# Four images through a four-layer network on one core: a new interleave of their steps, with later weight loads

## The diff under test

The string is a new one. `qk_load` of the first layer becomes a step `sides` that stands in the order by itself (letters A to D), and `shift`, which had no work, goes; the first MLP product `fc1` is two steps with one PSUM tile each in place of one step with two. The first layer's weights (segments 2 and 3) are loaded behind the first `rel_load` and not at the start, the third layer's (segments 4 and 5) behind the second `rel_rows` and not at the second image's `qk_load`. `b_proj0` moves into segment 1.

```diff
-    (None, [("rel", 2 * NPOS * 6), ("bv0", C), ("pad_mask", WS + 1)]),
-    (None, [("b_proj0", C), ("w_proj0", 2 * C), ("w_fc1_0", 2 * F)]),
+    (None, [("rel", 2 * NPOS * 6), ("bv0", C), ("pad_mask", WS + 1), ("b_proj0", C)]),
+    (None, [("w_proj0", 2 * C), ("w_fc1_0", 2 * F)]),
...
-    CHAIN += [("rel", 0, 1), ("parts", 0, 1), ("v", 0, 1), ("rel_load", 0, 1), ("qk_load", 0, 1), ("shift", 0, 1),
+    CHAIN += [("rel", 0, 1), ("parts", 0, 1), ("v", 0, 1), ("rel_load", 0, 1),
...
-              ("stats", LN_OF_MLP[_l], 1), ("ln", LN_OF_MLP[_l], 1), ("fc1", _l, 1), ("fc2", _l, 1)]
+              ("stats", LN_OF_MLP[_l], 1), ("ln", LN_OF_MLP[_l], 1), ("fc1", _l, 2), ("fc2", _l, 1)]
...
-    "aaabcabcaacbdabbbdaacababcdaaaaadbacabbabbcbbaaaaaadbbbaabccaaadcbcaacdccabcbbbabcccabbacdbbbadbcccbcddc"
-    "babcddaabbccdcabddcddcabaccdcabcdabcdacbcadadbcddbbccaddbcddadcbddcdacdadcdbbcdabaadccbbabddbaadbbadcaba"
-    "cadadacabbdccacacdacadbbbabbabbccabddadbddbcdccdbdcbcbcdacddccabddcacdddddbddcdcadbdbcdabdcdcdcdcdcbdcbd"
+    "ababaaadbccdbccAcaaaadbcaaaaaaabbBabdadaaaaabbbbbbabbaacCaabccdaadbbbbbbaccccacccbbacbDabbdbbccaccccbaab"
+    "ddddbcbaccaccabdddabccdcbacadbbcdddacddbcadbcacbdbcdcdddcbcbddccaddcbbdadbaacdcaadadbbabdadabaadbbacdba"
+    "aaacdadabcbbbdcccabcdcbdacbbbaddabccbccbcbcabcabcabdddcbdbcddbdcacdddcaddddddcddcadbdcabddccdbcddcdcdcdb"
+    "dacd"
...
-            for n in L0_SEGMENTS:
-                load(n)
...
-                if (stage, k, u) == ("qk_load", 0, 1):
+                if (stage, NTH.get((stage, k, u))) == ("rel_load", 0):
+                    for segment in L0_SEGMENTS:
+                        load(segment)
+                if (stage, NTH.get((stage, k, u))) == ("rel_rows", 1):
                     for segment in L2_SEGMENTS:
                         load(segment)
...
-                if (stage, k) == ("qk_load", 0):
+                if stage == "sides":
...
-                    for m in range(FM):
-                        use = uses[m // 4]
-                        if m % 4 == 0:
-                            for count in inputs(use, *USES["ln", LN_OF_MLP[k], u, 0]):
-                                pe.wait_ge(*count)
+                    for count in inputs(uses[0], *USES["ln", LN_OF_MLP[k], u, 0]):
+                        pe.wait_ge(*count)
+                    for m in range(4 * n, min(4 * n + 4, FM)):
```

More of the change, by code:

```diff
@@ L109 @@
     ("rel", [("w_proj1", 2 * C), ("bv1", C)]),
-    ("b_proj0", [("dft", NT * 2 * MODES), ("fw1", FP * P), ("idft", 3 * N)]),
+    ("w_proj0", [("dft", NT * 2 * MODES), ("fw1", FP * P), ("idft", 3 * N)]),
 ]
@@ L153 @@
 INTERLEAVE = (
-    "aaabcabcaacbdabbbdaacababcdaaaaadbacabbabbcbbaaaaaadbbbaabccaaadcbcaacdccabcbbbabcccabbacdbbbadbcccbcddc"
-    "babcddaabbccdcabddcddcabaccdcabcdabcdacbcadadbcddbbccaddbcddadcbddcdacdadcdbbcdabaadccbbabddbaadbbadcaba"
-    "cadadacabbdccacacdacadbbbabbabbccabddadbddbcdccdbdcbcbcdacddccabddcacdddddbddcdcadbdbcdabdcdcdcdcdcbdcbd"
+    "ababaaadbccdbccAcaaaadbcaaaaaaabbBabdadaaaaabbbbbbabbaacCaabccdaadbbbbbbaccccacccbbacbDabbdbbccaccccbaab"
+    "ddddbcbaccaccabdddabccdcbacadbbcdddacddbcadbcacbdbcdcdddcbcbddccaddcabbdadbaacdcaadadbbabdadabaadbbacdba"
+    "aaacdadabcbbbdcccabcdcbdacbbbaddabccbccbcbcabcabcabdddcbdbcddbdcacdddcaddddddcddcadbdcabddccdbcddcdcdcdb"
+    "dacd"
 )
@@ L162, in order @@
     chains = [iter([(stage, k, u, n) for stage, k, steps in CHAIN for n in range(steps)]) for u in range(B)]
-    return [next(chains["abcd".index(image)]) for image in INTERLEAVE]
+    return [next(chains["abcd".index(image)]) if image in "abcd" else ("sides", 0, "ABCD".index(image), 0) for image in INTERLEAVE]
 ORDER = order()
@@ L173 @@
 ATTENTIONS = [_u for _s, _k, _u, _n in ORDER if (_s, _k) == ("parts", 1)]
-OPERANDS = [_u for _s, _k, _u, _n in ORDER if (_s, _k) == ("qk_load", 0)]
+OPERANDS = [_u for _s, _k, _u, _n in ORDER if _s == "sides"]
 GROUPS = [(_k, _u, ATTN_STEPS[_k][_n][1]) for _s, _k, _u, _n in ORDER if _s == "attn" and ATTN_STEPS[_k][_n][::2] == ("S", 0)]
@@ L189, in psum_uses @@
         kinds = {"ln": "s", "qk": "b", "v": "b", "rel": "bb", "rel_rows": "b", "top": "b", "top_rows": "s",
-                 "mix": "s", "proj": "b", "fc1": "bb", "fc2": "b", "hid": "s", "adapt": "b", "dft": "b",
+                 "mix": "s", "proj": "b", "fc1": "b", "fc2": "b", "hid": "s", "adapt": "b", "dft": "b",
                  "mix1": "b", "mix2": "b", "idft": "b"}.get(stage, "")
@@ L204 @@
 LAST_STEP = {step[0]: step for step in ORDER}
-TOPS = [_u for _s, _k, _u, _n in ORDER if (_s, _k) == ("top_rows", 1)]
+TOPS = [_u for _s, _k, _u, _n in ORDER if (_s, _k, _n) == ("top", 1, TOP_STEPS[1] - 1)]
 LAST_L0 = [_u for _s, _k, _u, _n in ORDER if (_s, _k) == ("fc1", 0)][-1]
@@ L556, in _ @@
                 if (stage, k, u) == ("stats", LN_L1, LAST_L0):
-                    for count in all_filled([USES["fc1", 0, u2, 0][1] for u2 in range(B)]):
+                    for count in all_filled([USES["fc1", 0, u2, 1][0] for u2 in range(B)]):
                         sp.wait_ge(*count)
@@ L767, in _ @@
                     have(pe, f"w_fc1_{k}")
-                    for m in range(FM):
-                        use = uses[m // 4]
-                        if m % 4 == 0:
-                            for count in inputs(use, *USES["ln", LN_OF_MLP[k], u, 0]):
-                                pe.wait_ge(*count)
+                    for count in inputs(uses[0], *USES["ln", LN_OF_MLP[k], u, 0]):
+                        pe.wait_ge(*count)
+                    for m in range(4 * n, min(4 * n + 4, FM)):
                         for kt in range(2):
-                            last = mm(tile(use)[:, m % 4 * N:(m % 4 + 1) * N], w_fc1_all[k][:, kt, m * P:(m + 1) * P],
+                            last = mm(tile(uses[0])[:, m % 4 * N:(m % 4 + 1) * N], w_fc1_all[k][:, kt, m * P:(m + 1) * P],
                                       xt_all[u][:, kt, :], start=kt == 0, stop=kt == 1)
-                        if m % 4 == 3 or m == FM - 1:
-                            last.then_inc(full[use[0]], 1)
+                    last.then_inc(full[uses[0][0]], 1)
                 if stage == "fc2":
                     have(pe, f"w_fc2_{k}")
-                    for count in inputs(uses[0], *USES["fc1", k, u, 0]):
+                    for count in inputs(uses[0], *USES["fc1", k, u, 0], *USES["fc1", k, u, 1]):
                         pe.wait_ge(*count)
@@ L795, in _ @@
                 if stage == "adapt":
-                    pe.wait_ge(hid_step, (NTH[stage, k, u] + 1) * 3)
+                    pe.wait_ge(hid_step, (NTH["hid", 0, u] + 1) * 3)
                     for count in inputs(uses[0]):
@@ L837, in _ @@
                 if stage == "idft":
-                    pe.wait_ge(z_step, (NTH[stage, k, u] + 1) * 3)
+                    pe.wait_ge(z_step, (NTH["mix2", 0, u] + 1) * 3)
                     for count in inputs(uses[0]):
@@ L938, in _ @@
                     have(act, "b_fc1")
[L939 to L943, removed]
+                    act.wait_ge(*filled(uses[0]))
+                    for m in range(4 * n, min(4 * n + 4, FM)):
+                        last = nc.scalar.activation(ft[u][:, m, :], tile(uses[0])[:, m % 4 * N:(m % 4 + 1) * N], ACT.Gelu,
                                                     bias=b_fc1[:, k, m:m + 1])
-                        if m % 4 == 3 or m == FM - 1:
-                            last.then_inc(taken[use[0]], 1)
+                    last.then_inc(taken[uses[0][0]], 1)
                 if stage == "hid":
@@ L1201, in _ @@
                     gp.memset(v[u][:, :, :, HD], 1.0).then_inc(setup_v[u], 1)
-                if stage in ("parts", "fc1"):
+                if stage in ("parts", "fc1") and n == 0:
                     norm, bias = (LN_OF_ATTN, "b_proj") if stage == "parts" else (LN_OF_MLP, "b_fc2_")
```

## The program it belongs to

```python
x = window_attention_with_relative_positions(ln(x)) + x   # windows of 14x14, 12 heads of 16
x = x + fc2(gelu(fc1(ln(x))))                             # 192 -> 768 -> 192
x = x + adapter(ln(x))                                    # 192 -> 12 -> 192
x = x + attention(ln(x)); x = x + mlp(ln(x))              # global attention over 256 tokens, 12 heads
x = x + irfft2(softshrink(block_mlp(rfft2(x))))           # 8 blocks of 24 channels, as products with DFT tables
```

## Where the time went without the edit

| | before |
|---|---|
| time, median of 3 | 370.94 us (370.55 to 371.76) |
| profiled execution | 367.06 us, span 365.2 us |
| mean granted TensorE clock | 0.902 |
| TensorE busy | 319.5 us (87%) |
| VectorE / ScalarE / GpSimd busy | 177.6 / 140.4 / 39.7 us |
| TensorE waits for `q_side<-rel_turned` | 13.4 us in 3 waits |
| TensorE's longest other wait, for VectorE at L1001 | 6.2 us |

### Profiler output for the unedited kernel

One profiled execution on the slowest core, in us unless ns is written; L12 is line 12 of the kernel. 1 busy time (PEld: TensorE's weight loads), 2 busy tenths in 40 slices (PEclk: granted clock), 3 DMA queues, 4 the chain that ended last, 5 costly groups with the idle time before them and its releaser, 6 DMA issues. The chain is left out here.

```text
span 365.2 us, 6348 instructions
## 1 busy us (share of the span) xinstructions
PE 319.5 (87%) x2460; PEld 251.9 (69%) x2460; DVE 177.6 (49%) x439; ACT 140.4 (38%) x255; POOL 39.7 (11%) x87
## 2 busy tenths in 40 slices
PE   1877695799789989899998979798889999999996
PEld 1665574776467768778877757545566877988986
DVE  3522256423434544573664797748954731530125
ACT  3353311042203165326665325165275556244030
POOL 1252000000000210200301031001020000120000
PEclk9999969555855699999999999959999999999999
DMA  8944449200111011000071037810171000000002
GB/s 248 244 153 126 145 136 324 56 2 23 50 49 34 5 42 38 3 2 3 6 206 49 3 99 217 262 47 2 28 205 31 3 1 3 2 23 0 0 2 66
DMA packets 19575, 26.85 MB, mean 74 GB/s; under 512 B 2821, under 2 KB 15889, under 8 KB 19162
## 3 DMA queue, kind: packets, MB, share of 16 engines
q1 hardware_dynamic: 17978, 23.61, 23.3%
q10 hardware_dynamic: 1568, 2.84, 2.1%
HBM read 15.14 MB, written 8.21 MB: 64 GB/s over the span
## 5 line engine op out<-in xcount | busy, mean ns | idle before, releaser
L1083 DVE TENSOR_REDUCE top<-big 98x4 f32<-98x784 f32 (+1 forms) x48 | 51.5, 1094 | 55.5 <-PE big L595 43.3
L920 ACT ACTIVATE probs<-big 98x784 f32<-98x784 f32 (+1 forms) x48 | 43.1, 923 | 55.9 <-PE big L581 44.9
L774 PE MATMUL big<-area,par 128*128 128x256 f32 x192 | 43.0, 381 | 0.6 <-DVE top L1083 0.6
L774 PEld LDWEIGHTS big<-area,par 128*128 128x128 f32 x192 | 35.9, 190 | 7.0 <-issue 2.4
L595 PE MATMUL big<-k_side,q_side 47*98 47x196 f32 x192 | 28.7, 463 | 13.4 <-DMA q_side<-rel_turned 13.4
L595 PEld LDWEIGHTS big<-k_side,q_side 47*98 47x98 f32 x192 | 23.2, 234 | 16.7 <-issue 15.6
L1151 DVE TENSOR_TENSOR x<-big,x 128x384 f32<-128x384 f32 x20 | 11.1, 555 | 44.7 <-PE big L784 33.4
L784 PE MATMUL big<-par,area 128*128 128x192 f32 x192 | 32.8, 327 | 0.1
L1194 POOL TENSOR_TENSOR var<-mv,eps 128x2 f32<-128x2 f32 x20 | 4.1, 205 | 258.8 <-DVE mv L996 258.8
L784 PEld LDWEIGHTS big<-par,area 128*128 128x128 f32 x192 | 31.2, 189 | 0.8 <-issue 0.6
L581 PE MATMUL big<-q_side,k_side 48*98 48x196 f32 x192 | 27.2, 419 | 0.6 <-DMA q_side<-area 0.6
(11 more groups left out here) (119 smaller groups left out, 445.1 us busy)
## 6 DMA issues: line engine op xcount, KB each, us to landing
rel_scratch<-area ACTq DMA_DIRECT2D x4, 660.0 KB, 5.2
qs<-q_parts SPq DMA_DIRECT2D x4, 576.0 KB, 4.8
ks<-k_main SPq DMA_DIRECT2D x4, 384.0 KB, 5.7
par<-packed SPq DMA_DIRECT2D x1, 1440.0 KB, 5.8
q_side<-rel_turned SPq DMA_DIRECT2D x16, 84.0 KB
par<-packed SPq DMA_DIRECT2D x1, 1154.0 KB, 9.4
q_parts<-qk_part SPq DMA_DIRECT2D x4, 288.0 KB, 2.8
par<-packed SPq DMA_DIRECT2D x1, 1056.0 KB, 11.3
```

What stands on the lines that cost most here:

```text
L774: last = mm(tile(use)[:, m % 4 * N:(m % 4 + 1) * N], w_fc1_all[k][:, kt, m * P:(m + 1) * P], xt_all[u][:, kt, :], start=kt == 0, stop=kt == 1)
L920: nc.scalar.activation(probs[nth % 2][0:rows, kt, :, 0:cols], tile(uses[0])[0:rows, :].rearrange("p (j n) -> p j n", j=GH)[:, :, 0:cols], ...
L1083: vec.tensor_reduce(into, src, AX.X, ALU.max, negate=True).then_inc(taken[uses[0][0]], 1)
```

## On the chip

Faster: a run takes 6.7% less time than it did.

The changed kernel takes 345.35 us (median of 4 runs, 344.29 to 348.89), the kernel before 370.75 us beside it: a ratio of 0.933, with a 95% interval of 0.925 to 0.940. In the profiled executions the span falls from 365.2 to 342.4 us, by 22.8 us. TensorE issues the same 2460 matmuls in both; its busy time falls from 319.5 to 302.6 us (16.9 us) and its idle time from 45.7 to 39.8 us (5.9 us). So three quarters of the gain is the same work done faster, at a mean granted clock of 0.955 after 0.902.

What follows compares the result with a forecast made beforehand. TensorE, busy 87% of the span, was taken as the bound. 371 us less 34 (13.4 waits, 21 clock) plus 10 remaining gave 347, or 346 with a later wait; 8 times in 10 between 330 and 366 us.

Steps and rivals of the forecast that it cites:

- The waits: First layer, before three images' first maxima: TensorE waits 3.23, 5.97 and 4.17 us for turned rows, 13.4 us to win.
- The clock: Behind the second and third of these waits, 47.6 us at about half clock would be 26.3: some 21 us to win.
- The sum: Whole kernel: 13.4 + 21 = 34 us can be won, about 10 us likely remains, leaving 347 or 346 us.
- One wait of the third image remains, with half a low stretch: First layer: the third image's relative load stands behind big loads; a wait of some 4 us remains, about 10 in all.
- The second image's rows no longer stand in the queue behind the big loads: First layer: these rows are no longer queued behind the 1440 and 1154 KB weight loads, which took 5.8 and 9.4 us.
- The first wait shrinks as the first layer's loads leave the start: Before the first image's first maxima: the 3.23 us wait should shrink too; no size given for the shrinking.
- A 6.2 us wait for VectorE near 230 us: Taken as a later wait near 230 us: a few us more to win, 346 us instead of 347.
- The way to a slower kernel: Moved loads delay first and third image about 6 us each, second attention waits anew: near 380 us; slower 0.13.

## Review

### Why the prediction was right, and where its steps missed

The forecast was 346 us, and the kernel took 345.35 us. The main cause is the one it named. TensorE bounds the kernel; in the old order it stood 3 to 6 us before an image's first maxima in the first layer, waiting for transfers, and behind two of these waits it ran at half clock for long stretches (25.10 us at 0.50 and 22.52 us at 0.51). The new order puts other images' work into the waits. That the clock is the larger part is shown by a run that kept the old order and merely filled the waits with matmuls that serve nothing: it took 354.75 us in place of 370.69 us, though the filling overran the waits by 11.1 us. That the sum came so close is in part luck, as told below.

**The waits.** At stake were 13.4 us of waiting for the turned rows. After the change 4.0 us are left, and a new wait of 1.3 us for the padded keys' row stands beside them: 8.1 us won.

**The clock.** The prediction put it at 21 us, from the two long stretches. TensorE's busy time fell by 16.9 us for the same matmuls. In the kernel with filled waits these matmuls took 294.4 us (318.9 us less 24.5 us of filling), so the low clock cost about 25 us before the change and still about 8 us after it. The prediction left out the low stretch behind the first wait (0.78 over 15.45 us). The Trainium skill's page "TensorE: Matmul & The Clock Gate" gives, in its section "Terms", the cost of a gated clock as the time at the low level times the share of the clock that is missing. The mean clock was 0.902 over 365.2 us and is 0.955 over 342.4 us, so the time at half clock fell from (1 - 0.902) x 365.2 / 0.5 = 71.6 us to 30.8 us, and that page's rule makes of it an estimate of 20.4 us. The measured 16.9 us are near it; part of the low time before was spent waiting (clock 0.75 in the second wait, 0.79 in the third), where the clock costs nothing.

**The sum.** 8.1 and 16.9 us are 25.0 us, against a forecast of 24 us: 34 us at stake, less 10 us that were expected to remain. But by these figures about 38 us were at stake (13.4 + 25) and about 13 us are left (4.0 + 1.3 + 8): both terms were some 4 us too small, and their errors cancel. That is luck. In the profiled run 2.2 us of other idle time came on top, so that the span fell by 22.8 us.

**One wait of the third image remains, with half a low stretch.** This step failed. The third image doesn't wait at all. The first and the second still wait 2.28 and 1.75 us, and two low stretches of 13.55 us (at 0.62) and 15.84 us (at 0.57) follow.

**The second image's rows no longer stand in the queue behind the big loads.** This step failed. In the kernel before, the third layer's loads, issued at 50.90 us, landed 5.8 and 9.4 us later, so they were all but through when these rows left at 60.43 us. From first issue to use the rows took 5.5 us before (60.43 to 65.90 us), 3.4 us of it the four issues themselves, and 6.6 us after (60.41 to 67.04 us). The wait shrank because the fourth image's products and 4.3 us of attention (six steps, not five) now run meanwhile, not because the transfer got faster. In the changed kernel with the third layer's loads back ahead of the second image's operand transfers, this wait vanished and the kernel took 340.80 us, so this part of the change is no gain. With the second image's maxima put back right behind its turning, TensorE stood 6.75 us before them, and by the ratios the kernel took 12.7 us more.

**The first wait shrinks as the first layer's loads leave the start.** It shrank from 3.23 to 2.28 us and ends at the same moment (44.47 and 44.45 us), so the step gave nothing where it was expected. The rows left 1.2 us sooner (38.15 and 39.31 us) but took 6.3 us to their use and not 5.2 us; the moved loads, 1.7 MB issued at 33.05 us, now stand just ahead of them in the queue. That these loads are the reason is not shown by a run of its own. What the loads' place does was missed: moving the first and the third layer's loads gives 0 us with the old order (370.55 us), but with the new order the first layer's must be late. With the first and the third layer's loads put back to their old places the changed kernel took 355.99 us, with only the third layer's put back 340.80 us, a difference of 15.2 us. First-layer loads at the start delay the first image's relative terms (a wait of 4.89 us) and, by delaying the queue, its row of maxima (5.33 us). In the old order the same loads cost no such wait: TensorE turned the first image's terms at 36.65 us without standing before them.

**A 6.2 us wait for VectorE near 230 us.** This was misread: it is the start of the kernel, where nothing can run yet, and it grew to 8.2 us. So the last microsecond of the forecast, from 347 to 346 us, rests on nothing. The later wait, for the second attention's operands, was 3.06 us and is 3.51 us.

**The way to a slower kernel.** The prediction feared that the moved loads would delay the first and the third image by about 6 us each, and that a new wait would open in the second attention. Neither came: the first image waits 2.28 us, the third not at all, and the second attention's wait grew by 0.45 us. Waits of about 5 us came the other way round, with the loads left in their old places under the new order, and that kernel was still 14.7 us faster than the one before.

### What to carry to other kernels

A wait of a few microseconds on the engine that bounds a kernel costs more than its length when the clock falls behind it: fill it with work that is ready, from another image, before looking for a faster transfer. When the order of a shared queue changes, look again at every large load in it, since a place that cost nothing in the old order can be worth 15 us in the new one; and test the parts of such a change together as well as alone, as the loads' place showed nothing alone. When a wait shrinks, read issue and use of the transfer as well: here the transfer got slower while the wait shrank. And when a sum comes out right, check its terms one by one: here two errors of about 4 us cancelled.

### What the runs showed of the hardware

The low clock outlasts the wait by far. Behind the 5.97 us wait of before it stayed at 0.50 for 25 us in which TensorE was busy all the time, and behind a wait of only 2.28 us after the change it was 0.62 on average for 13.55 us. With the waits filled by idle matmuls it showed no low clock until 224 us.

Loads from one queue hold up transfers of another. In the changed kernel with the first and the third layer's weight loads put back to their old places, the first image's row of maxima, two transfers of 6 KB from ScalarE's queue, was used 9.2 us after the first was issued (57.12 to 66.28 us), with 2.6 MB of loads issued from SyncE's queue 4 us ahead of it (at 53.09 us). In the changed kernel itself, issued at 57.43 us and ahead of these loads, it held up nothing at 61.19 us. The Trainium skill's page "DMA: Bandwidth & Descriptors", in its section "Issuing engines are not separate DMA queues", says that transfers from all issuing engines run on the same 16 DMA engines and interleave; the trace agrees by these numbers.

The issues have a price of their own: the ten transfers of an image's relative terms keep SyncE's queue for 8 us (24.20 to 32.33 us in the kernel of 340.80 us), and whatever stands behind them leaves that much later.
